# Attention block on one core: two of four output folds in another PSUM bank, and one output tile instead of two turned beside attention

**Profile.** How to read it: one execution, slowest core, us unless ns; L and a number is a source line. 1 busy time by engine, 2 the same in 40 slices (tenths; PEclk the granted TensorE clock), 3 DMA queues, 4 the chain that set the end, 5 groups by cost and what they waited for, 6 DMA issues and landing times.

```text
span 3869.0 us, 59829 instructions
## 1 busy us (share of the span) xinstructions
PE 3560.3 (92%) x15920; PEld 2801.6 (72%) x15920; DVE 3248.5 (84%) x4413; ACT 2585.8 (67%) x3802; POOL 2819.1 (73%) x1232
## 2 busy tenths in 40 slices
PE   3999999997899999998889999999887999999987
PEld 1777777775578787776657778787665777777766
DVE  5888888898888888888878888888887888888885
ACT  2577777776367777777636777777753777777764
POOL 5688887885377878888456787878835888888872
PEclk8999999998899999999989999999998999999999
DMA  5322222222322222222232222222223222222222
GB/s 212 74 49 49 50 54 45 47 82 73 130 58 46 56 50 54 49 43 89 73 124 51 49 56 47 55 46 50 81 93 101 52 50 54 50 55 50 44 79 79
DMA packets 336557, 256.12 MB, mean 66 GB/s; under 512 B 227664, under 2 KB 252240, under 8 KB 333136
## 3 DMA queue, kind: packets, MB, share of 16 engines
q1 hardware_dynamic: 336208, 252.08, 25.7%
HBM read 86.02 MB, written 56.62 MB: 37 GB/s over the span
## 4 chain that ended last, share of the span: by engine, by line
PE 65%; DVE 11%; issue 11%; POOL 9%; ACT 2%; DMA 1%; SPq 0%; DVEq 0%; POOLq 0%; ACTq 0%
PE ps L999 13%; PE ps L1047 9%; PE ps L1048 9%; PE ps L1018 9%; PE ps L1066 8%; PE ps L1067 8%; POOL pl L454 8%; DVE nm L703 2%; PE ps L1030 2%; PE ps L1031 2%; DVE ps L720 2%; PE ps L1167 1%; PE ps L1146 1%; PE ps L1148 1%; PE ps L1147 1%
## 5 line engine op out<-in xcount | busy, mean ns | idle before, releaser
L454 POOL TENSOR_TENSOR pl<-probs,ph 128x1024 fp32r<-128x1024 f32 x1024 | 2445.6, 2398 | 672.2 <-ACT ph L568 663.1
L564 ACT ACTIVATE probs<-ps 128x512 f32<-128x512 f32 x2048 | 1109.3, 593 | 544.4 <-PE ps L1067 458.8
L703 DVE TENSOR_REDUCE nm<-ps 128x1 f32<-128x1024 f32 x1024 | 1247.7, 1220 | 237.4 <-PE ps L1018 234.9
L568 ACT ACTIVATE ph<-probs 128x1024 fp32r<-128x1024 f32 x1024 | 1086.3, 1061 | 287.8 <-PE ps L1048 277.8
L1047 PE MATMUL ps<-ph,v_hl 128*128 128x512 f32 x2048 | 826.3, 403 | 74.8 <-POOL pl L454 56.6
L1066 PE MATMUL ps<-q_hh,k_hl 128*128 128x512 f32 x2048 | 811.6, 396 | 16.1 <-ACT probs L564 14.1
L1048 PE MATMUL ps<-pl,v_hl 128*128 128x512 f32 x2048 | 808.2, 395 | 0.0
L1067 PE MATMUL ps<-q_lm,k_h 128*128 128x512 f32 x2048 | 806.2, 394 | 0.0
L1018 PE MATMUL ps<-k_hl,q_hh 128*128 128x512 f32 x2048 | 671.7, 410 | 61.9 <-DVE o_st L738 46.2
L724 DVE TENSOR_TENSOR ps<-ps,probs 128x512 f32<-128x512 f32 x896 | 625.6, 698 | 44.5 <-ACT probs L564 3.1
L720 DVE TENSOR_TENSOR ps<-ps,probs 128x512 f32<-128x512 f32 x896 | 620.5, 693 | 25.8 <-ACT probs L564 22.0
(11 more groups left out here) (102 smaller groups left out, 3004.9 us busy)
## 6 DMA issues: line engine op xcount, KB each, us to landing
q_hh<-rs SPq DMA_DIRECT2D x224, 128.0 KB, 2.4
k_hl<-rs SPq DMA_DIRECT2D x224, 128.0 KB, 2.4
xb<-in_x_dram SPq DMA_DIRECT2D x16, 1024.0 KB, 8.1
w_halves<-w_scratch SPq DMA_DIRECT2D x128, 128.0 KB, 2.6
z_scratch<-xb SPq DMA_DIRECT2D x16, 1024.0 KB, 4.5
ot_low<-ot SPq DMA_DIRECT2D x128, 128.0 KB, 2.2
vt<-z_scratch SPq DMA_DIRECT2D x64, 256.0 KB, 2.8
out_dram<-vt SPq DMA_DIRECT2D x64, 256.0 KB, 2.9
```

Of the source, the lines that this page charges most:

```text
L454: nc.gpsimd.tensor_tensor(pl[:, u % 2, :], probs[:, u % 2, :], ph[:, u % 2, :], ALU.subtract).then_inc(pl_ready, 1)
L564: e = nc.scalar.activation(probs[:, u % 2, i * W:(i + 1) * W], ps[:, BANK_S[(2 * u + i + 64 * s) % 3], :], ACT.Exp, scale=SCALE).then_inc( ...
L568: nc.scalar.activation(ph[:, u % 2, :], probs[:, u % 2, :], ACT.Copy).then_inc(ph_ready, 1)
L703: nc.vector.tensor_reduce(nm4[:, q % 2, i, kc // 2:kc // 2 + 1], scores, op=ALU.max, axis=AX.X, negate=True).then_inc(mx_free, 1)
```

**Timings so far.**

| what | value |
|---|---|
| median of three runs | 3870.7 us |
| profiled execution: its time, and its span | 3870.97 us, 3869.0 us |
| PE, DVE, POOL, ACT busy in the span | 92%, 84%, 73%, 67% |
| 1240 to 1370 us (inside attention): PE, DVE, POOL, ACT busy | 126.29, 113.69, 106.63, 97.16 of 130 us |
| 1822 to 1910 us (most of batch 1's last slot): PE, DVE, ACT, POOL busy | 70.23, 70.44, 60.73, 56.18 of 88 us, granted clock 0.88 |
| 1910 to 1950 us (its tail): PE, DVE, ACT busy | 34.97, 33.29, 10.04 of 40 us, granted clock 0.91 |

**Computes.**

```python
def block(x, ...):                       # x + attn(group_norm(x, 32 groups))
    xp = jnp.transpose(x, (0, 2, 3, 1))
    xn = _layernorm(xp, gamma1, beta1)
    q, k, v = jnp.split(xn @ w_qkv + b_qkv, 3, axis=-1)      # 8 heads of 64
    scores = jnp.einsum('bhqd,bhkd->bhqk', q, k) * scale
    o = jnp.einsum('bhqk,bhkd->bhqd', jax.nn.softmax(scores, axis=-1), v)
    o = _layernorm(o.reshape(b, f, t, c), gamma2, beta2)
    return jnp.transpose(o @ w_out + b_out + xn, (0, 3, 1, 2))
```

**Patch.** The folds of units 21 and 29 go to bank 3, where the projections are made, in every slot but a batch's last; they wait for that bank's last reader, and the next users of the bank wait for the division. The folds of units 5 and 13 stay in bank 4. DVE takes a fold after both of the unit's sums, not between them. POOL adds an output's two halves after its subtraction of that unit, not ahead of it. The last fold of a batch no longer has its halves added by a DMA and POOL: PE adds them with two products with the halves of the identity. In the last slot the reloads of the outputs and of the projection's weights are spread over six units, and only tile 0 is normed and turned; tile 1 goes to the tail, whose order on DVE is new. The next batch's group root on ACT comes ahead of the tail's last output step, and its x is loaded after the last scores.

```diff
-BANK_FOLD = BANK_MX[0]
...
+BANK_FOLD = {u: BANK_PROJ if u in (21, 29) else BANK_MX[0] for u in FOLD}
+LOAD_OB, LOAD_WO, LOAD_Z = {6: 0, 8: 1, 13: 2, 15: 3}, {16: 0, 21: 1}, 14
+OUT_EARLY = 1
+OUT_STATS = {20: (0, (0, 1)), 23: (1, (0,)), 24: (1, (1,)), 29: (2, (0,)), 30: (2, (1,))}
 OUT_STD = 22
-OUT_NORM = {22: (0, 0, 4), 24: (1, 0, 2), 25: (1, 2, 4)}
-OUT_TURN = {24 + n: divmod(n, NK) for n in range(OUT_EARLY * NK)}
+OUT_NORM = {22: 0}
+OUT_TURN = {24: (0, 0), 25: (0, 1), 27: (0, 2), 28: (0, 3)}
...
+def fold_bank(slot, u):
+
+    return BANK_FOLD[u] if slot.has_next else BANK_MX[0]
...
-                if u == LOAD_OB:
+                if u in LOAD_WO:
                     sp.wait_ge(pv_done, slot.units)
-                    sp.dma_start(wo_h.bitcast(F32), wo_dram[0]).then_inc(wo_in, 16)
-                    sp.dma_start(wo_l.bitcast(F32), wo_dram[1]).then_inc(wo_in, 16)
+                    half = LOAD_WO[u]
+                    sp.dma_start((wo_h, wo_l)[half].bitcast(F32), wo_dram[half]).then_inc(wo_in, 16)
+                if u in LOAD_OB:
+                    t = LOAD_OB[u]
                     for i in range(2):
                         sp.wait_ge(o_out[i], slot.stores)
-                    for t in range(NT):
-                        sp.dma_start(ob[:, t * 4:(t + 1) * 4, 0:C - DH],
-                                     o_v[bass.ds(b, 1), :, t * 4:(t + 1) * 4, 0:C - DH].rearrange("o p t c -> (o p) t c")
-                                     ).then_inc(ob_in[t], 16)
+                    sp.dma_start(ob[:, t * 4:(t + 1) * 4, 0:C - DH],
+                                 o_v[bass.ds(b, 1), :, t * 4:(t + 1) * 4, 0:C - DH].rearrange("o p t c -> (o p) t c")
+                                 ).then_inc(ob_in[t], 16)
...
-                bring_low(Slot(b + 1, 0, 0), -1)
                 if not final:
-                    sp.wait_ge(pv_done, b * (HEADS * UNITS) + HEADS * UNITS)
+                    sp.wait_ge(s_ready, b * (2 * HEADS * UNITS) + 2 * HEADS * UNITS)
                     load_x(b, 1)
...
-                pool.wait_ge(low_in, slot.h * (16 * NT) + 16 * (q + 1))
+                pool.wait_ge(low_in, slot.aligned * 16 + 16 * (q + 1))
                 nc.gpsimd.tensor_tensor(ot[0:DH, :], ot[0:DH, :], ot_low[:, :], ALU.add).then_inc(both_ready, 1)
             def unit(slot, u):
-                if u - 1 in TAKE and not (slot.first and TAKE[u - 1] < 0):
-                    add_halves(slot, TAKE[u - 1])
                 pool.wait_ge(ph_ready, slot.units + (u + 1))
                 pool.wait_ge(pv_done, slot.two_before(u))
                 nc.gpsimd.tensor_tensor(pl[:, u % 2, :], probs[:, u % 2, :], ph[:, u % 2, :], ALU.subtract).then_inc(pl_ready, 1)
+                if u - 1 in TAKE and not (slot.first and TAKE[u - 1] < 0):
+                    add_halves(slot, TAKE[u - 1])
             def sum_squares(b, ahead, t):
...
-                add_halves(Slot(b + 1, 0, 0), -1)
...
-                output_hi(b, *OUT_TURN[UNITS - 1])
+                output_std(b, 1)
+                output_std(b, 2)
                 take_output(Slot(b + 1, 0, 0), -1)
-                output_std(b, 2)
-                for n in range(2 * NK, NT * NK):
-                    if n == 2 * NK + 2:
+                for t in range(1, NT):
+                    if t == 2:
                         output_std(b, 3)
-                    output_hi(b, *divmod(n, NK))
+                    for k in range(NK):
+                        if not final and t == 3 and k == 3:
+                            group_std(b, 1)
+                        output_hi(b, t, k)
                 if not final:
                     norm_first(b, 1)
...
                 sum_block(slot, u, 0)
+                sum_block(slot, u, 1)
                 if folds:
                     q = FOLD[u]
                     if q < 0:
-                        take_fold(slot.h - 1, NT - 1, slot.stores - 16 * NT // 2)
+                        take_fold(slot.h - 1, NT - 1, slot.stores - 16 * NT // 2, fold_bank(slot, u))
                     else:
-                        take_fold(slot.h, q, slot.stores, direct=not slot.has_next)
-                sum_block(slot, u, 1)
+                        take_fold(slot.h, q, slot.stores, fold_bank(slot, u), direct=not slot.has_next)
                 if steps:
                     ahead, q, step = steps[0]
                     reduce_max(slot.h + ahead, q, step, slot.mx, slot.mx_half, u)
...
-                output_lo(b, *OUT_TURN[UNITS - 1])
+                output_norm(b, 1)
                 output_norm(b, 2)
+                output_lo(b, 1, 0)
+                if not final:
+                    channel_stats(b, 1, 0)
                 take_fold(b * HEADS + (HEADS - 1), NT - 1, 0, direct=True, bank=BANK_ACC)
-                for half in range(2):
-                    output_stats(b, 3, half)
-                for c in range(NK):
-                    output_lo(b, 2, c)
-                    if c == 1:
-                        output_norm(b, 3)
-                    residual(b, 0, c)
-                    if not final and c > 1:
-                        channel_stats(b, 1, c - 2)
-                for c in range(NK):
-                    output_lo(b, 3, c)
-                    if not final and c == 2:
-                        channel_moments(b, 1)
-                    residual(b, 1, c)
-                    if not final and c < 2:
-                        channel_stats(b, 1, c + 2)
-                if final:
-                    for t in (2, 3):
-                        for c in range(NK):
-                            residual(b, t, c)
-                else:
+                output_lo(b, 1, 1)
+                residual(b, 0, 0)
+                output_lo(b, 1, 2)
+                output_stats(b, 3, 0)
+                residual(b, 0, 1)
+                output_lo(b, 1, 3)
+                output_stats(b, 3, 1)
+                residual(b, 0, 2)
+                if not final:
+                    channel_stats(b, 1, 1)
+                output_norm(b, 3)
+                output_lo(b, 2, 0)
+                residual(b, 0, 3)
+                output_lo(b, 2, 1)
+                if not final:
+                    channel_stats(b, 1, 2)
+                residual(b, 1, 0)
+                output_lo(b, 2, 2)
+                residual(b, 1, 1)
+                if not final:
+                    channel_stats(b, 1, 3)
+                output_lo(b, 2, 3)
+                residual(b, 1, 2)
+                if not final:
+                    channel_moments(b, 1)
+                output_lo(b, 3, 0)
+                residual(b, 1, 3)
+                if not final:
                     group_moments(b, 1)
-                    residual(b, 2, 0)
+                output_lo(b, 3, 1)
+                residual(b, 2, 0)
+                if not final:
                     group_variance(b, 1)
                     group_scale(b, 1)
+                output_lo(b, 3, 2)
+                if not final:
                     group_norm(b, 1, 0)
-                    residual(b, 2, 1)
+                residual(b, 2, 1)
+                output_lo(b, 3, 3)
+                if final:
+                    for t, c in ((2, 2), (2, 3), (3, 0), (3, 1), (3, 2), (3, 3)):
+                        residual(b, t, c)
+                else:
                     group_norm(b, 1, 1)
                     group_norm(b, 1, 2)
                     residual(b, 2, 2)
...
+                pe.wait_ge(both_ready, slot.aligned + (q + 1))
...
+            def fold_last(slot, bank):
+
+                pe.wait_ge(ot_ready, slot.h * NT)
+                pe.wait_ge(acc_ready, slot.units)
+                for i in range(4):
+                    w = slice(i * P, (i + 1) * P)
+                    for half in range(2):
+                        nc.tensor.matmul(ps[:, bank, i * DH:(i + 1) * DH], ot[:, w], ident[:, half * DH:(half + 1) * DH],
+                                         start=(half == 0), stop=(half == 1))
+                    last = nc.tensor.matmul(ps[:, bank, 5 * DH + i:5 * DH + i + 1], acc[:, 1, w], ones[:, :],
                                             start=True, stop=True)
                 last.then_inc(fold_full, 1)
...
-                    pe.wait_ge(mx_free, slot.mx_half + steps_before(slot, u))
-                    fold_output(slot, FOLD[u])
+                    bank = fold_bank(slot, u)
+                    if bank != BANK_PROJ:
+                        pe.wait_ge(mx_free, slot.mx_half + steps_before(slot, u))
+                    elif u == 21 and not slot.odd:
+                        pe.wait_ge(v_lo, slot.h * NT + (NT + 3))
+                    elif u == 21:
+                        pe.wait_ge(vt_ready, slot.pair * NT + 2 * NT)
+                    elif not slot.odd:
+                        pe.wait_ge(vt_ready, slot.pair * NT + (NT + 2 if slot.has_pair else NT))
+                        pe.wait_ge(v_lo, slot.h * NT + 2 * NT)
+                    else:
+                        pe.wait_ge(v_lo, slot.h * NT + (NT + 3))
```

(54 more changed lines are left out.)

**Effect.** Change in run time: -2.3%.

The changed kernel takes 3781.65 us, median of four runs (3779.39 to 3783.05), against 3869.59 us before in the same comparison: a ratio of 0.9773 with a 95% interval of 0.9756 to 0.979, 88 us faster. I had forecast 3825 us.

The account below looks back on a forecast made before the run. Inside attention PE was taken to set the pace (97% busy, DVE 87%), both stopping at folds. From 3870.7 us, less 38 for folds, 3 for POOL's order and 5 for last slot and tail: about 3825 us, between 3798 and 3852.

Parts of the forecast that it names:

- The folds: Units 21 and 29: PE freed from 56 waits of 0.77 us for DVE's division, 43 us; counted 35 to 43.
- the discount to 35 to 43 us: Folds of units 21 and 29: of PE's 43 us of waits, 35 to 43 us were counted as gain.
- nearly full: DVE in units 20 to 31; its later turn removes its own 0.79 us, so it doesn't hold the gain back entirely.
- POOL's order: POOL's new order brings PE's low part sooner: perhaps 5 us in all, entered in the sum as 3.
- a low part that comes sooner at each query tile: POOL's new order brings a low part sooner once for each query tile, perhaps 5 us in all.
- Last slot and tail: Each batch: last slot gives 5 us, tail takes about 4, last fold gives 1; 8 in all, 5 in the sum.
- the 20 that I expected: Last slots, with fewer ACT output steps and DVE remainders and norms: a gain of 5 us in each batch.
- 16 for the work: Tail: the DVE work taken from the last slot comes back there and takes about 4 us in each batch.
- the last fold's shorter path: Last fold of each batch: its shorter path gives 1 us.
- The sum itself: Whole kernel: 3870.7 - 38 - 3 - 5, about 3825 us; chance of faster 0.91.
- DVE's work that moves into the tail: Four remainders and a norm of 4 x 0.81 us leave the last slot; about 6 us return in the tail.
- The other side: Tail exposes DVE's 6 us and as much in PE's waits, bank 3 waits eat folds' gain: 3895 us; slower 0.05.

**Why the prediction had the direction right and the size wrong.**

The kernel became 88 us faster (3869.59 to 3781.65 us); I had forecast 45 us, 3825 us with a range of 3798 to 3852, and the time lies below it. **The main causes are two. The folds' change alone (two of four folds in another bank, and DVE dividing after both sums) gave 58.9 us. The end of one stall in the last slot of each batch gave the rest: the loads in pieces alone gave 28.7 us, and POOL's new order alone ends the same stall, with 29.5 us. The folds' change and the loads in pieces together gave 85 to 87 us (ratio 0.978), with the whole change inside the interval.** The folds' change with POOL's order and the old block of loads wasn't run, so which of the two cures is named is a choice.

A slot is one head of a batch, in 32 units, and a gain of a stretch is read from two traces, as the growth of the shift between the starts of the same instruction of ACT in each unit.

- **The folds (counted at 38 us, measured 58.9).** The mechanism was right: at units 21 and 29 no projection covers DVE's division, PE stood still for 0.77 us, and 56 folds make 43 us. With the bank alone, the kernel was 45.6 us faster. One step that failed was the discount to 35 to 43 us for a DVE that is "nearly full": DVE's turn was treated as what lets PE's gain through. It is a gain of its own, 13.4 us, since DVE stood for 0.79 us ahead of each reciprocal between two sums that it could have made. With the bank alone its waits there were 114.4 us in 120, and with its new order 28.2 us in 25. Part of the bank's gain is the clock, for which the prediction had no term: behind four of the 56 old folds, all of a unit 29, the granted clock fell to the lower level for 3.4 us each, behind the one shown below after a wait of 0.82 us. With the folds' change alone none of the four falls is left, and the changed kernel shows 1.00 at the place of the one shown. Around these four the shift between the traces grows by 2.9 us over three units, against 0.9 to 1.3 at most other folds of a unit 29; at half the speed four falls of 3.4 us cost some 7 us, an estimate. The Trainium skill's page "TensorE: Matmul & The Clock Gate", Part 1, gives an idle TensorE 1.2 GHz and a busy one 2.4 GHz. The trace has these two levels, but here the lower one also came behind a short stop of a PE that was otherwise busy.

Before the change, PE's timeline behind that fold of a unit 29, and the windows around it (length, busy us of PE, PEld, DVE, ACT and POOL, granted clock, DMA share, GB/s):

```profile
1383.88 0.79 PE L1018 MATMUL ps<-k_hl,q_hh 128*128 128x512 f32 x2 [0.82 <-DVE o_st L738]
```

```profile
1380.00:1384.00 4.00, 3.06 (x21) 2.36 (x20) 3.08 (x6) 2.56 (x4) 3.39 (x2) 1.00 0.10 5
1384.00:1388.00 4.00, 4.00 (x11) 3.13 (x12) 3.06 (x4) 1.20 (x2) 1.31 (x1) 0.57 0.16 33
```

- **The loads (counted at nothing, measured 28.7 us).** This step was missing from the sum: the prediction doesn't name the spread of the loads over six units, and gives no reason for leaving it at nothing. The kernel before had a row that said otherwise, in the view of waits, and I didn't follow it:

```profile
POOL ot L446 <- DMA ot_low<-ot: 32.4, 8, 5.2
```

These are eight waits, of which four belong to the batches' last fold; with the loads in pieces alone four are left, 18.9 us in sum. The other four, one for each batch, are short (2.59 us in the one shown), but they stand ahead of a chain: 5.5 MB issued in one block (896 KB four times, 1024 KB twice) keep the DMA engines full, a copy of 128 KB issued behind them lands after 7.4 us instead of 2.2, POOL waits for it with PE's next operand undone, PE stands for 3.58 us, and the granted clock is then 0.53 over 11 us (these figures are batch 1's). Over the four batches such falls lasted 37.5 us, by estimate 19 us of time; with the loads in pieces there is none in these units. The Trainium skill's page "DMA: Bandwidth & Descriptors", Queues, rings and completion order, says that each DMA engine takes the descriptors of a ring in their order; the late copy agrees with that. Over four batches the stretch cost 26 us, though the waits that begin it make only 32.4 - 18.9 = 13.5 us.
- **POOL's order (counted at 3 us).** Alone it made the kernel 29.5 us faster, by the same stall seen from the other end: with the sum of the halves behind the subtraction, a late copy holds up nobody. Beside the spread loads and the folds' change it was worth nothing: 3779.03 us with it, 3779.28 without. It is a second cure of one illness, and the two must not be added. The step named in the forecast, a low part that comes sooner at each query tile, is there too: alone the order took 15 us off slots 0 to 6, of which some 5 are left beside the folds' change (69.9 against 64.5 us), and the last slot's second half loses 7. It moves waits more than it ends them: alone, it cut PE's and PEld's waits for the low part from 171.0 to 75.0 us, and PE's idle time ahead of the folds rose from 33.2 to 67.4 us. That the 3 us of the sum lie near the nothing that was left is luck.
- **Last slot and tail (counted at 5 us net, measured about nothing).** The forecast of the two parts had the right signs. Against the kernel with the old last slot and tail, the last slots, with fewer steps of ACT and DVE, gained 26.1 us, more than the 20 that I expected; the tail lost 18.0 us, as against 12 (16 for the work, less 4 for the last fold's shorter path). The rest went in slots 0 to 6, 10.6 us, by a cost that I had not looked for: it fits a fold's wait value of the form 31 x batch, for which PE ran 31 register operations in each of three batches in place of one. No run shows that by itself. The kernel with the old last slot and tail and all the rest took 3779.03 us.
- **The sum itself.** The text of the forecast has 35 to 43 us for the folds, 5 for POOL's order and 8 for last slot and tail; the sum took 38, 3 and 5, without saying why. Even the highest of each, 56 us, would have left the forecast 33 us above the measured time. DVE's work that moves into the tail, called about 6 us, is 7.3 by the rows it was taken from (4 x 1.02 + 4 x 0.81).
- **The other side.** I had named exposed tail work and waits for bank 3 as the way to 3895 us. The tail did lose 19 us against the kernel before. It was outweighed by what I had not counted. The waits for bank 3's last reader, DVE's remainders of V, are there: 22.5 us ahead of the changed kernel's folds, with matmul and weight-load rows added up, and 4.1 us with the folds' change alone. They didn't eat the gain of the folds.

What stays open: why POOL's order alone cost 7 us in the last slots' second halves, whether the 10.6 us in slots 0 to 6 are the wait value's, and how the four old folds with a fall of the clock differ from the 52 without.

**What to carry to other kernels.**

A short wait at the head of a chain is priced by what stands behind it: look for a small copy queued behind large loads, then follow it through the engine that waits to the one that sets the pace, and add the clock's fall where the trace shows one. When a change holds several parts, ask of each whether it removes a stall of its own or the same one, since two cures of one stall don't add. Here a fold in a bank that the next products don't need was worth 0.81 us each time, and one more independent sum ahead of DVE's read of the fold 0.24 us.

**What the runs showed of the hardware.**

- A stop of PE of 3.58 us in otherwise busy attention was followed by a stretch of 11 us at a granted clock of 0.53. A single stop of 0.82 us behind a fold was followed by 4 us at 0.57; this happened behind four of 56 folds with such a stop.
- A copy of 128 KB, which landed in 2.2 us in the median, took 7.4 to 8.5 us in the four batches' last slots of the kernel before; in the one shown it was issued 4 to 11 us behind 5.5 MB on the same queue.
- Where the value that a fold waits for took 31 register operations of PE in a batch in place of one, a slot of four folds was mostly 0.4 to 0.6 us longer, and nothing where the value was a constant. Other parts of the two kernels differed too, outside these slots.
